# An attention and expert kernel: normalisation moved between two maxima, query stacks turned by DMA

## The diff under test

`normalize` moves from behind both maxima of u = 3 to between them. The turns of batch 1's second half and of batches 2 and 3 are no longer jobs of TensorE: SP transposes `q_wide` to `q_st` by DMA, two transfers (one for each 128 tokens) for each half of the heads, and TensorE waits for `q_turned` before the first maximum of the half. As the turns leave the list of small jobs, the rotation of the banks changes from (4, 0) on. From (14, 1) on, where no maxima are left, all small jobs take the bank `MISC`; before, that held from step 15 on. The function `sooner` was without effect and is gone.

```diff
         def units(n, u):
 
             first = CG * (KT * n + u + LOOK)
-            mine = range(first + sooner(n, u - 1), first + CG + sooner(n, u))
-            return [[r for r in mine if r < CG * TILES and (r < first + CG) == now] for now in (True, False)]
+            return range(min(first, CG * TILES), min(first + CG, CG * TILES))
...
-            if b + 1 < B:
-                ops += {(1, 3, "b"): [("turn", 2 * b + 2)], (3, 3, "a"): [("turn", 2 * b + 3)]}.get(at, [])
+            if b == 0:
+                ops += {(1, 3, "b"): [("turn", 2)]}.get(at, [])
...
-                    settle(op, RING[places % len(RING)] if n < STEPS - 1 else MISC)
+                    settle(op, RING[places % len(RING)] if own else MISC)
...
+            def turn_q(b):
+
+                sp.wait_ge(qp_ok, b)
+                for half in range(2):
+                    for t in range(QT):
+                        if b > 1 or half:
+                            sp.dma_start(q_st[b][:, PAIRS // 2 * half:PAIRS // 2 * (half + 1), P * t:P * (t + 1)],
+                                         q_wide[b % 2][:, t, HEADS // 2 * half:HEADS // 2 * (half + 1)]
+                                         .rearrange("p h w -> p (h w)"), transpose=True).then_inc(q_turned[2 * b + half], 16)
...
             for b in range(2, B):
                 sp.wait_ge(mask_ok, b - 1)
                 load_mask(b)
+                turn_q(b - 1)
                 if b == B - 1:
                     load_w(3)
...
             load_w(4)
+            turn_q(B - 1)
             load_w(5)
...
-                    if KT * n + u + LOOK < TILES:
-                        row_max(*divmod(KT * n + u + LOOK, KT))
-                    if u == TURN_AT and n:
-                        normalize(n - 1)
+                    for c in range(CG):
+                        if KT * n + u + LOOK < TILES:
+                            row_max(*divmod(KT * n + u + LOOK, KT), [c])
+                        if (u, c) == (TURN_AT, 0) and n:
+                            normalize(n - 1)
...
-                    if g % 2 == 0:
+                    if g == 0 and b > 1 or g == GROUPS // 2 and b:
+                        pe.wait_ge(q_turned[2 * b + g // 2], 16 * QT)
+                    elif g % 2 == 0:
                         pe.wait_ge(q_ok, 2 * b + g // 2 + 1)
```

More of the change, by code:

```diff
@@ L198, in build @@
         RING = [MISC, MAXB, MAXB + 1]
-        def sooner(n, u):
-            return False
         def units(n, u):
             first = CG * (KT * n + u + LOOK)
-            mine = range(first + sooner(n, u - 1), first + CG + sooner(n, u))
-            return [[r for r in mine if r < CG * TILES and (r < first + CG) == now] for now in (True, False)]
+            return range(min(first, CG * TILES), min(first + CG, CG * TILES))
         def max_bank(n, w, c):
@@ L236, in build @@
         mt_ok, ms_in = sem("mt_ok"), sem("ms_in")
+        q_turned = sems("q_turned", 2 * B)
         kp_chain, kp_ok = sem("kp_chain"), sem("kp_ok")
@@ L317, in build @@
             for u in range(KT):
-                own, ahead = units(n, u)
-                ahead = [("max", r) for r in ahead]
-                for op in [("max", r) for r in own] + misc_ops(n, u, "a") + ahead + misc_ops(n, u, "b"):
-                    settle(op, RING[places % len(RING)] if n < STEPS - 1 else MISC)
+                own = [("max", r) for r in units(n, u)]
+                for op in own + misc_ops(n, u, "a") + misc_ops(n, u, "b"):
+                    settle(op, RING[places % len(RING)] if own else MISC)
                     places += 1
@@ L1305, in _ @@
                         fill(3)
-                    own, ahead = units(n, u)
+                    own = units(n, u)
                     for c in range(CG):
-                        if c < len(own):
+                        if own:
                             max_unit(own[c])
@@ L1317, in _ @@
                         misc_op(*op)
-                    for r in ahead:
-                        max_unit(r)
                     if u in VALUES_AT and n:
```

## The program it belongs to

```python
def _L0_xattn_ref(values, key, query, mask, W_out, b_out):   # values = key = ctx, query = layernorm(x)
    energy = jnp.einsum('nqhd,nkhd->nhqk', q, k)
    energy = jnp.where(mask == 0, jnp.float32(-1e+20), energy)
    attn = jax.nn.softmax(energy / np.float32(np.sqrt(D)), axis=3)
    out = jnp.einsum('nhqk,nkhd->nqhd', attn, v).reshape(N, Lq, H * D)
    return out @ W_out.T + b_out
...
    x = x + _L0_xattn_ref(ctx_1024, ctx_1024, _layernorm(x, axis=-1), mask_Bx1xSxS2_ik1, L0_xattn_W_out, L0_xattn_b_out)
    x = x + _L0_ffn_ref(_layernorm(x, axis=-1), L0_ffn_gate_w, ...)
```

## The kernel as it stood

| | |
|---|---|
| median of 3 runs (lowest to highest) | 216.21 us (216.06 to 216.73) |
| profiled execution, its own time | 216.2 us |
| its span (first to last instruction) | 214.4 us |
| granted TensorE clock, mean of the span | 0.998 |
| VectorE, ScalarE, GpSimd busy | 76%, 68%, 61% |
| mean DMA rate | 88 GB/s |

### Its profile

One profiled execution on the slowest core, in us unless ns is written; L12 is line 12 of the kernel. 1 busy time (PEld: TensorE's weight loads), 2 busy tenths in 40 slices (PEclk: granted clock), 3 DMA queues, 4 the chain that ended last, 5 costly groups with the idle time before them and its releaser, 6 DMA issues.

```text
span 214.4 us, 5607 instructions
## 1 busy us (share of the span) xinstructions
PE 198.8 (93%) x2166; PEld 126.7 (59%) x2166; DVE 163.9 (76%) x420; ACT 145.4 (68%) x181; POOL 130.5 (61%) x219
## 2 busy tenths in 40 slices
PE   1899899999999999999999999999989999999992
PEld 0564445454545555555444545787768888888871
DVE  4999988988798888987889701589976648667673
ACT  4773778888688887887887758568545454655541
POOL 6067897888798877927317600685804756577640
PEclk9999999999999999999999999999999999999999
DMA  6845994534018520040000004211005411322003
GB/s 166 255 98 100 295 333 141 174 80 171 3 42 224 100 83 3 3 122 6 3 0 3 0 6 137 84 66 35 2 6 148 170 50 42 139 78 62 0 0 98
DMA packets 14858, 18.91 MB, mean 88 GB/s; under 512 B 1456, under 2 KB 9456, under 8 KB 14832
## 3 DMA queue, kind: packets, MB, share of 16 engines
q1 hardware_dynamic: 14224, 18.17, 29.3%
q10 hardware_dynamic: 608, 0.39, 0.7%
HBM read 14.59 MB, written 0.56 MB: 71 GB/s over the span
## 4 chain that ended last, share of the span: by engine, by line
PE 62%; DVE 22%; issue 5%; ACT 4%; POOL 4%; DMA 2%; POOLq 0%; DVEq 0%; ACTq 0%
PE ps L1239 28%; DVE junk L854 14%; PE ps L1224 14%; PE ps L1154 6%; PE ps L1195 3%; PE ps L1209 3%; PE ps L1106 2%; DMA vN<-in_ctx 2%; DVE g_p L1018 1%; PE ps L1116 1%; DVE prob L1013 1%; DVE k_st L1018 1%; POOL xhat L621 1%; PE ps L1110 1%; POOL v_st L707 1%
## 5 line engine op out<-in xcount | busy, mean ns | idle before, releaser
L854 DVE CUSTOM_DVE_ANT_0 junk<-ps,mask_b 128x512 bf16<-128x512 f32 x128 | 81.6, 686 | 11.3 <-PE ps L1154 11.2
L523 ACT ACTIVATE prob<-ps 128x1024 f32<-128x1024 f32 x64 | 65.5, 1026 | 18.6 <-PE ps L1209 17.0
L786 POOL TENSOR_TENSOR prob<-prob 128x512 f32<-128x512 f32 x32 | 43.5, 1380 | 39.8 <-ACT prob L541 30.1
L1154 PE MATMUL ps<-k_st,q_st 51*64 51x512 bf16 x256 | 41.5, 391 | 2.6 <-DVE rmax L854 0.8
L1239 PE MATMUL ps<-xn_p,w_p 128*128 128x512 f32 x168 | 42.8, 398 | 0.3 <-issue 0.3
L1195 PE MATMUL ps<-q_st,k_st 51*64 51x256 bf16 x512 | 40.9, 277 | 0.0
L1239 PEld LDWEIGHTS ps<-xn_p,w_p 128*128 128x128 f32 x168 | 30.8, 188 | 7.3 <-issue 0.8
L1224 PE MATMUL ps<-prob,v_st 128*32 128x256 f32 x512 | 34.1, 385 | 1.1 <-DVE o_nat L867 0.9
L541 ACT ACTIVATE prob<-ps 128x1024 f32<-128x1024 f32 x17 | 17.5, 1029 | 16.6 <-PE ps L1239 14.7
L1154 PEld LDWEIGHTS ps<-k_st,q_st 51*64 51x64 bf16 x256 | 13.6, 104 | 20.0 <-issue 9.8
L1209 PE MATMUL ps<-mask_t,identb 64*64 64x512 bf16 x128 | 24.8, 378 | 0.0
(11 more groups left out here) (139 smaller groups left out, 335.8 us busy)
## 6 DMA issues: line engine op xcount, KB each, us to landing
prob<-comb_dram SPq DMA_DIRECT2D x16, 256.0 KB, 3.3
w_raw<-in_ffn SPq DMA_DIRECT2D x9, 384.0 KB, 4.1
k_st<-k_part SPq DMA_DIRECT2D x36, 64.0 KB
mask_i<-in_mask SPq DMA_DIRECT2D x4, 512.0 KB, 5.5
mask_ti<-in_maskT SPq DMA_DIRECT2D x4, 512.0 KB, 5.8
mask_s<-mask_t SPq DMA_DIRECT2D x8, 128.0 KB, 3.0
vN<-in_ctx SPq DMA_DIRECT2D x1, 768.0 KB, 8.2
kT<-in_ctxT SPq DMA_DIRECT2D x1, 512.0 KB, 8.7
```

The source lines that it names most:

```text
L523: nc.scalar.activation(prob[n % 2][:, u].rearrange("p j q -> p (j q)"), ps[:, bank:bank + 2, :].rearrange("p a q -> p (a q)"), ACT.Exp, sc ...
L786: G.tensor_tensor(own, own, cb[k % 3], ALU.mult).then_inc(scaled_ok, 1)
L854: V.tensor_tensor_reduce(out=junk[:, (CG * tile + c) % 3, :], in0=ps[:, max_bank(n, w, c), :], in1=mask_b[:, QT * b + t, :], scale=1.0, sc ...
L1154: ins = T.matmul(ps[half:half + RG, max_bank(n, w, c), :], rows(q_st, b, c)[:, 2 * g + i, P * t + half:P * t + half + RG], rows(k_st, b, c ...
```

## Forecast, written ahead of the run

TensorE, busy for 93% of the span, was taken as the bound, with GpSimd's split capping its gains. The terms 1.44 + 0.37 + 0.31 + 0.09 - 1.14 = 1.07 us took 216.2 to 215.1 us; range 214.2 to 219.4.

## On the chip

About level: a run takes 0.32% less time than it did.

| | before | after |
|---|---|---|
| median of 10 runs | 216.21 us | 215.57 us |
| ratio, 95% interval | | 0.9968 (0.9955 to 0.9981) |
| span of the profiled execution | 214.4 us | 213.9 us |

The change gains 0.64 us, 0.3%, where 1.07 was forecast. The measured time lies in the range, and the gain is about the 0.3% that a measurement can tell from nothing. So the sum has to be read term by term. The spans differ by 0.5 us. In this table a step runs from one shift on TensorE to the next (L1106 before, L1114 after), read from the two timelines of TensorE; "ledger" is the sum of the prediction's terms for that step, in us, a gain with a minus sign.

What follows compares the result with a forecast made beforehand.

Steps and rivals of the forecast that it cites:

- The loss of 0.38 at n = 1, 6 and 10: Where one job stands between two pairs of maxima, the delayed second maximum holds a bank longer: 0.38 us each, -1.14 in all.
- The output transposes: They start 0.09 us sooner, not 0.5, as a maximum holds their bank; only the third keeps the gain: +0.09.
- The open turn steps: After (3, 3), (7, 3) and (11, 3), removing the turn gains 0.48 us each until GpSimd holds the shift: +1.44.
- the two closed ones: After (5, 3) and (9, 3), removing the turn gains nothing, since GpSimd's split already holds the shift.
- GpSimd is the cap: The shift also needs GpSimd's split, plus 0.15 us to hand over, which limits what TensorE can win.
- The wait at (14, 0): The values there no longer wait 0.45 us for the normalisation; GpSimd limits the gain to 0.37 us.
- The banks: From (14, 1) on, the first feed-forward product no longer idles 0.31 us for the gate's copy: +0.31.
- The DMA transposes: At the tight first halves of batches 2 and 3, two transposes land within 4.37 us, like a copy: cost 0.
- Rival 1: Late transposes delay the first maximum of batches 2 and 3, at (6, 1) and (10, 1): 218.5 us, chance 0.25.
- Rival 3: GpSimd or VectorE also holds the three open turn shifts, or transposes come half a microsecond late: 216.6 us, chance 0.20.
- Rival 2: DMA transposes go block by block, landing at 8.7 us or later in batches 2 and 3: 224.9 or more, chance 0.07.
- Rival 4: The second maximum's delay of 0.38 us is taken up elsewhere in the three places: 214.0 us, chance 0.08.

Runs made afterwards that it cites:

- x4: The changed kernel with the normalisation put back behind both maxima at n = 1, 6 and 10 only: 214.59 us, ratio 0.9925 to the kernel before.
- x1: The kernel before with only the normalisation moved between the two maxima of u = 3, all turns still on TensorE: 218.96 us, ratio 1.0123.
- x7: The changed kernel with GpSimd's last operation of every shift done twice: 218.90 us, ratio 1.0107 to the kernel before.
- x2: The changed kernel with the normalisation back behind both maxima, DMA transposes and changed banks kept: 216.34 us, ratio 1.0009 to the kernel before.
- x8: The changed kernel with TensorE's code moved by 96 instructions of idle waits ahead of its first work: 222.12 us, ratio 1.025 to the kernel before.
- x10: The changed kernel with TensorE's code moved by 32 instructions of idle waits ahead of its first work: 214.69 us, ratio 0.9928 to the kernel before.
- x5: The changed kernel with all first halves turned on TensorE and the normalisation behind both maxima at n = 1, 5, 6, 9, 10: 213.59 us, ratio 0.9859.
- x6: The changed kernel with the normalisation behind both maxima at n = 1, 6, 10 and each DMA transpose cut into two of 128 x 256: 216.81 us.

## Looking back

### Why the prediction was right, and where not

**The loss of 0.38 at n = 1, 6 and 10**: measured 0.36 to 0.38 each, confirmed by x4, and for five more places by x1.

**The output transposes, 0.09 each**: 0.08 to 0.09. The obvious guess was 0.5; the bank's holder stood in the way, as worked out.

**The open turn steps, 0.48 each, and nothing in the two closed ones**: 0.47 to 0.48; step 9 came out 0.06 longer, within the 0 to 0.09 by which the output transpose's gain is lost again there. That GpSimd is the cap was argued from a margin of 0.13 us; x7 shows it, and x2 shows that the two parts need each other.

**The wait at (14, 0), 0.37**: 0.35. At (3, 0) nothing, as said.

**The banks, 0.31**: mis-sized. The row's idle time was taken as the price; alone it measured 0.45 in the trace and 0.5 in the time.

**The DMA transposes, priced at 0**: the failed step, "I take 0, because the copy has the same size and both ends in SBUF". What did not carry over first was the 0.59 to issue, which is 1.26 for a transpose. The median landing was near the copy's (2.6 against 3.0), but the slowest was 4.6 against 3.5. The issue took up most of the margin: 1.26 + 2.6 and the 0.25 until TensorE starts, which the prediction left out, are 4.1 of the 4.37 us. With the code packet on top (landings after 3.9 and 3.3, an issue of 2.10) TensorE started at 4.84, and 0.55 was lost in step 5. Rival 1 named this place and this mechanism, at both batches and larger; one batch had it. Rival 3 had it as a side branch, transposes late by half a microsecond; its main claim, a tighter cap in the open turn steps, fell. Rival 2 fell: two transposes with eight blocks between them land within 4.6 us in batch 2 and, at the worst, 5.65 after SP began in x8's batch 3, not 8.7. Rival 4 fell by x4. The Trainium skill (VectorE: DVE Perf Modes, The three transpose paths) gives 1309 ns for a block; here four blocks in one DMA need 1.26 us to issue, so its figure is near one DMA's issue and not a block's share. The Trainium skill's rule that transposes are as fast as ordinary DMAs (Advanced Engine Details and Errata, X-Bar Transpose) agrees with the median landing (2.6 against 3.0) and not with the issue (1.26 against 0.59).

**The sum**: 1.07 forecast, 0.64 measured. The terms of steps 1 to 13 came to -0.30 for -0.76, the difference being step 5; the end gave 0.2 more; the start's 0.34 lies within what traces of the same start differ by. That the measured time still lies near the forecast is in part luck: an end priced 0.2 too low made up some of the 0.55 lost at the stack. The range, 214.2 to 219.4, was wide. x10, which has only the late stack removed, ends at 214.7, 0.4 beyond my 215.1; the end's term explains half of that.

### What to carry to other kernels

Where engines feed each other in a ring, write the start of each period as the latest of the lines that meet there, each with its handover time, and work out every edit against all of them: work removed from the busiest engine was worth next to nothing alone here, a harmless reordering cost 2.7 us alone, and together with the right choice of places they gave 2.6. Ask of each buffer who held it before, for moving a result forward delays what it overtook. Take a transfer off a tight path even if it usually makes it: here a DMA with about 0.3 us to spare came late or in time with the place of the code, which 32 instructions moved.

### What the runs showed of the hardware

- A DMA transpose of two-byte elements, SBUF to SBUF, took 1.25 to 1.26 us of SP's queue for 128 x 512 as for 128 x 256, where a copy of 128 KB took 0.59. The data of a 128 x 512 transpose moved in about 0.6 us (in the DMA view of the changed kernel from 88.0 to 89.3 us).
- Where a packet of instructions fell near a running transpose, the next issue took 1.97 to 2.29 us in six traces and 1.6 in two (x5, x7), in place of 1.26. A shift of TensorE's code by 32 instructions removed it from batch 2, worth 0.5 us of the kernel.
- In the one run of x8 whose trace is kept TensorE stood idle for 2.16 us, and the granted clock of the stretches behind it was 0.56 and 0.59, the lower of its two levels (1.2 GHz) for most of four microseconds, after which it was 1.00 again; idle times of up to 1.18 us in x6 were not followed by this. The wait there cost more than its length: the step took 10.18 us instead of 7.1.

```profile
98.00:100.00 2.00, 1.84 (x23) 1.01 (x26) 1.05 (x3) 0.32 (x1) 0.53 (x3) 0.56 0.47 78
100.00:102.00 2.00, 2.00 (x26) 0.85 (x22) 0.26 (x2) 1.13 (x3) 0.41 (x2) 0.59 0.84 252
102.00:104.00 2.00, 2.00 (x37) 1.21 (x29) 1.72 (x5) 1.67 (x3) 0.00 (x1) 1.00 0.23 64
```

(Stretches of x8: us, busy time of PE, PEld, DVE, ACT and POOL with the instructions, granted clock, DMA share, GB/s.)
